# A macaron block with FP4 feed-forward layers: a second version of both FFNs, of the front, of the q/k prelude and of the output projection

### Which function is being tuned?

```python
def fp4_quant_dequant(x):
    xb = x.reshape(shape[:-1] + (shape[-1] // 16, 16))
    scale = jnp.max(jnp.abs(xb), axis=-1, keepdims=True) / 6.0
    scale = jnp.maximum(scale, jnp.float32(1e-12))
    xn = xb / scale
    idx = jnp.searchsorted(_MID, jnp.abs(xn))      # grid 0 .5 1 1.5 2 3 4 6
    q = _GRID[idx] * jnp.sign(xn) * scale
def fp4_linear(x, w):
    return jnp.einsum('bsk,nk->bsn', fp4_quant_dequant(x), fp4_quant_dequant(w))
def ffn(x):                                        # 128 -> 352 -> 128
    h = silu(fp4_linear(x, w_gate)) * fp4_linear(x, w_up)
    return fp4_linear(h, w_down)
x = x + 0.5 * ffn(layernorm(x))
x = x + attention(layernorm(x))                    # 16 heads of 64, biases
x = x + 0.5 * ffn(layernorm(x))
```

### Which lines change?

The quantisation is written anew. The rounding no longer masks the exponent: ScalarE writes |code| times 2^22, VectorE takes its maximum with the magic number, adds the code in the same instruction, and subtracts in a second one. The subtraction for h goes from GpSimd to VectorE, for x from VectorE to GpSimd. The hidden values of the last group are scaled by VectorE. Half of the first normalisation goes to GpSimd, the rounding of x's float16 part to ScalarE. The residues of the q/k/v weights are computed behind FFN 1's groups, not ahead of them. The turning of h is done in two halves, and PSUM banks are dealt out differently, also in the output projection. The order of all engines in the FFNs changes.

```diff
# VectorE, one group's quantisation
-  tensor_reduce(am, src, max, abs);  tensor_scalar(scale, am, 1/6, 1e-12, mult, max);  reciprocal(inv, scale)
-  tensor_scalar(inv, inv, 1.0 - 2.0 ** -22, None, mult)
-  tensor_tensor(codes, src, wide(inv), mult)
-  tensor_scalar(m.bitcast(I32), codes.bitcast(I32), 0x7F800000, None, bitwise_and)
-  tensor_scalar(m, m, 1.0, MAGIC, max, mult)
-  tensor_tensor(codes, codes, m, add)
+def codes_h(g):
+    block_scale(blocks(hbuf), ham[g % 2], hsc[g % 2], hinv[g % 2])     # reduce, scale, reciprocal
+    nc.vector.tensor_tensor(blocks(hq), blocks(hbuf), wide(hinv[g % 2], HB), ALU.mult).then_inc(h_codes, 1)
+def round_h(g):
+    dve.wait_ge(h_abs, g + 1)
+    link(nc.vector.scalar_tensor_tensor(out=tiles(hq, 2), in0=ps[:, 6:8, 0:FF], scalar=MAGIC,
+                                        in1=tiles(hq, 2), op0=ALU.max, op1=ALU.add))
+    nc.vector.scalar_tensor_tensor(out=tiles(hd, 2), in0=ps[:, 6:8, 0:FF], scalar=MAGIC,
+                                   in1=tiles(hq, 2), op0=ALU.max, op1=ALU.subtract).then_inc(h_neg, 1)
...
+def groups(k):
+    for i in range(PAIRS - 1):
+        gate(g0 + i + 1)
+        round_h(g0 + i)
+        if i:
+            residual(g0 + i - 1, i - 1)
+        codes_h(g0 + i + 1)
...
+    round_h(g0 + PAIRS - 1)
+    scale_last(k)
# GpSimd, one group
-  tensor_copy(hsc2, hsc[:, HB:2 * HB]);  tensor_tensor(hd, hq, hm, subtract);  tensor_tensor(hs_, hd, hsc2, mult)
+def scale_h(g):
+    pool.wait_ge(h_neg, g + 1)
+    nc.gpsimd.tensor_scalar(hneg, hsc[g % 2], -SHRINK, 1.0, ALU.mult, ALU.mult).then_inc(h_taken, 1)
...
+    nc.gpsimd.tensor_tensor(hs_, hd, hneg, ALU.mult).then_inc(hq_ready, 1)
# ScalarE, one group
+def abs_h(g):
+    act.wait_ge(h_codes, g + 1)
+    nc.scalar.activation(ps[:, 6:8, 0:FF], tiles(hq, 2), ACT.Abs, scale=2.0 ** 22).then_inc(h_abs, 1)
+def groups(k):
+    for i in range(PAIRS):
+        if i + 2 < PAIRS:
+            silu(g0 + i + 2)
...
+        copy_h(g0 + i, 0)
+        if i + 1 < PAIRS:
+            abs_h(g0 + i + 1)
+        copy_h(g0 + i, 1)
+        if i + 3 < PAIRS:
+            copy_x(g0 + i + 3)
...
# TensorE, one group
-  gate_up(g0 + i + 2);  turn_h(g0 + i);     turn_x(g0 + i + 3, i + 3);  down(g0 + i)
+  gate_up(g0 + i + 2);  turn_h(g0 + i, 0);  turn_x(g0 + i + 3, i + 3);  turn_h(g0 + i, 1);  down(g0 + i)
# the front: VectorE
-  norm(0, 0, T, xn);  quantise(wraw, WALL);  quantise(xn, 2 * D);  quantise(xn[:, 2 * D:], (T - 2) * D);  ffn(0)
+  norm_apply(0, 2, xn)                    # tiles 8 to 15 are normalised by GpSimd
+  codes_x(0, 2)
...
+  gate(0)
+  codes_h(0)
+  dve.wait_ge(ln_done, T // 2)
+  codes_x(T // 2, T)
+  round_x(3, T // 2, T)
+  groups(0)
# behind the output projection: VectorE
-  quantise(...);  ffn(1)                  # for each of the four blocks, then the groups
+  codes_x(4 * b, 4 * b + 4)
+  if b < UNITS - 1:
+      round_x(4 + b, 4 * b, 4 * b + 4)
...
+  gate(PAIRS)
+  codes_h(PAIRS)
+  round_x(7, T - 4, T)
+  groups(1)
# output projection, PSUM banks of a block (b is 0 or 1)
-  pe.wait_ge(ocopy, CREDIT + 2 * UNITS * PAIRS - 1 + b)
-  o = ps[:, 6 - 2 * b + t // 2, (t % 2) * 2 * D:(t % 2 + 1) * 2 * D]
+  pe.wait_ge(ocopy, CREDIT + 2 * UNITS * PAIRS - b)
+  o = ps[:, 4 + 2 * b + t // 2, (t % 2) * 2 * D:(t % 2 + 1) * 2 * D]
```

More of the change, by code:

```diff
@@ L44 @@
 OB = 4
-ROOT = 5
+ROOT = 3
 MAGIC = 1.5 * 2.0 ** 22
 EPS = 1e-5
+FP = FC * P
+SIXTH = (1.0 + 2.0 ** -22) / 6.0
+TINY = 1e-12 * (1.0 + 2.0 ** -22)
+SHRINK = 1.0 - 2.0 ** -22
 CREDIT, DMA_CREDIT, OB_CREDIT = 2, 16, 4
@@ L170, in macaron_kernel @@
         xn, t1, t2 = A(T * D), A(T * D), A(T * D)
-        xs = A(2 * D)
+        xs = [A(2 * D) for _ in range(2)]
+        xm = A(2 * D)
         xs_hi, xs_lo = A(T * D, F16), A(T * D, F16)
         xt = A(4 * P, F16)
[L174 to L181, removed]
+        sil, hbuf, hq, hd = (A(2 * FF) for _ in range(4))
+        hs_ = tiles(A(2 * FP), 2)
+        ht = A(2 * FP)
+        HB = 2 * FF // QB
+        ham, hsc, hinv = ([A(HB) for _ in range(2)] for _ in range(3))
+        hneg, hlast = A(HB), A(HB)
+        WALL = 2 * FP + FF
+        WB = WALL // QB
+        wraw, wdq, wc, wm = (A(WALL) for _ in range(4))
+        wam, wsc, winv = (A(WB) for _ in range(3))
         ps = ctx.enter_context(nc.psum_tensor("ps", [P, 8, 512], F32))
@@ L241, in macaron_kernel, with turn_bank, scaled @@
         HEADS_MAX = H * MXH
+        X_CODES = [[1, 2, 2, 2, 3, 3, 3, 3], [4 + i // 2 for i in range(PAIRS)]]
+        def turn_bank(g, t):
+            return 6 * t if g % PAIRS == PAIRS - 1 else 5
+        def scaled(g):
+            return g - g // PAIRS
         def pool_share(s, last):
@@ L363, in _ @@
         def _(pool):
-            for s in (down_done, ht_ready, res_done, *qk_lo, vlo_done, ot_done,
-                      y_added, pv, ocopy, h_turned, h_taken, hq_ready, h_chain):
+            for s in (*qk_lo, vlo_done, ot_done,
+                      y_added, pv, ocopy):
                 pool.sem_inc(s, CREDIT)
@@ L377, in _, with apply_norm, clear_pad @@
                                     ).then_inc(ident_ready, 1)
+            def apply_norm(n, a, b, dst):
+                pool.wait_ge(rstd_done, n + 1)
+                for t in range(a, b):
+                    nc.gpsimd.tensor_scalar(dst[:, t * D:(t + 1) * D], x[:, t, :], mv[:, t, 0:1], ln_s[:, 5, t:t + 1],
+                                            ALU.subtract, ALU.mult).then_inc(ln_done, 1)
+            def clear_pad(k):
+                nc.gpsimd.memset(hs_[:, :, FF:FP], 0.0).then_inc(pad_h, 1)
+                pool.wait_ge(pad_h, k + 1)
@@ new lines, in scale_x @@
+            def scale_x(k, i):
+                XB = 2 * D // QB
+                n = PAIRS * k + i
+                cols = slice(i * 2 * D, (i + 1) * 2 * D)
+                blocks = lambda a: a.rearrange("p (b c) -> p b c", c=QB)
+                scale = qscale[:, i * XB:(i + 1) * XB].unsqueeze(2).broadcast_to([P, XB, QB])
+                pool.wait_ge(x_codes, X_CODES[k][i])
+                if n:
+                    pool.wait_ge(x_scaled, n)
+                nc.gpsimd.tensor_scalar(xm, t2[:, cols], MAGIC, 1.0, ALU.max, ALU.mult).then_inc(pool_chain, 1)
+                pool.wait_ge(pool_chain, 2 * n + 1)
+                nc.gpsimd.tensor_tensor(xm, t1[:, cols], xm, ALU.subtract).then_inc(pool_chain, 1)
+                pool.wait_ge(pool_chain, 2 * n + 2)
+                if n >= 2:
+                    pool.wait_ge(x_low, n - 1)
+                    pool.wait_ge(x_cast, n - 1)
+                nc.gpsimd.tensor_tensor(blocks(xs[n % 2]), blocks(xm), scale, ALU.mult).then_inc(x_scaled, 1)
@@ L378, in _ @@
+            clear_pad(0)
+            apply_norm(0, T // 2, T, xn)
+            scale_x(0, 0)
+            low_x(0, 0)
+            scale_x(0, 1)
+            scale_x(0, 2)
+            low_x(0, 1)
+            scale_x(0, 3)
+            low_x(0, 2)
             pool.wait_ge(o_in, 16 * 3)
@@ L413, in ffn @@
[L413 to L421, removed]
+            for i in range(PAIRS - 1):
+                scale_h(i)
+                if i + 3 < PAIRS:
+                    low_x(0, i + 3)
+                if i + 4 < PAIRS:
+                    scale_x(0, i + 4)
@@ L479, in _ @@
                 normalise(2 * UNITS - 1, part, PAIRS - 1)
-            ffn(1)
+            pool.wait_ge(scores, PS * PAIRS)
+            clear_pad(1)
+            scale_x(1, 0)
+            for i in range(1, 6):
+                scale_x(1, i)
+                low_x(1, i - 1)
+            low_x(1, 5)
+            for i in range(PAIRS - 1):
+                if 1 <= i < 3:
+                    low_x(1, 5 + i)
+                scale_h(PAIRS + i)
+                if i < 2:
+                    scale_x(1, 6 + i)
         @block.scalar
@@ L507, in ffn, with abs_x @@
-            def ffn(k):
-                g0 = PAIRS * k
[L509 to L518, removed]
+            def abs_x(n, a, b):
+                act.wait_ge(abs_in, n + 1)
+                nc.scalar.activation(t2[:, a * D:b * D], t1[:, a * D:b * D], ACT.Abs, scale=2.0 ** 22
+                                     ).then_inc(abs_out, 1)
@@ L519, in ffn, with low_w @@
+            def low_w(c):
+                act.wait_ge(w_resid, c + 1)
+                b = (1, 3, 6)[c]
+                nc.scalar.activation(w_lo[:, c * E:(c + 1) * E].rearrange("p (b c) -> p b c", b=2),
+                                     ps[:, b:b + 2, :], ACT.Copy, scale=WS).then_inc(wsplit, 1)
+            def groups(k):
+                g0 = PAIRS * k
+                for i in range(PAIRS):
                     if i + 2 < PAIRS:
                         silu(g0 + i + 2)
-                    if k == 0 and i == PAIRS - 1:
-                        square_root(1, 0, T - 2)
@@ L523, in ffn @@
-                    copy_h(g0 + i)
+                    if k == 0 and i + 3 == PAIRS:
+                        load_table(1, ACT.Sqrt)
+                    copy_h(g0 + i, 0)
+                    if i + 1 < PAIRS:
```

(198 more changed lines are left out.)

230 lines of the change are left out of this document (97 added, 133 removed).

### What did one profiled run look like?

One profiled execution on the slowest core, in us unless ns is written; L12 is line 12 of the kernel. 1 busy time (PEld: TensorE's weight loads), 2 busy tenths in 40 slices (PEclk: granted clock), 3 DMA queues, 4 the chain that ended last, 5 costly groups with the idle time before them and its releaser, 6 DMA issues.

```text
span 1287.7 us, 35225 instructions
## 1 busy us (share of the span) xinstructions
PE 1141.3 (89%) x13979; PEld 706.0 (55%) x13979; DVE 1151.6 (89%) x2110; ACT 959.7 (75%) x1264; POOL 759.6 (59%) x879
## 2 busy tenths in 40 slices
PE   3566767799999999999999999999999999998675
PEld 1345222256666666666666666666666666667454
DVE  7897987679999999999999999999999999874996
ACT  2222776578989889898988989888898989667421
POOL 0562003037677767767776777677677767992074
PEclk9697989789999999999999999999999999999887
DMA  4000777532331505233150513315051330000000
GB/s 117 1 1 1 268 286 250 177 75 52 58 78 33 108 3 108 50 61 76 35 108 3 108 49 62 75 36 108 3 108 38 72 72 15 3 2 2 1 13 22
DMA packets 65636, 88.10 MB, mean 68 GB/s; under 512 B 39040, under 2 KB 48192, under 8 KB 65472
## 3 DMA queue, kind: packets, MB, share of 16 engines
q1 hardware_dynamic: 65472, 85.84, 27.2%
HBM read 58.36 MB, written 27.33 MB: 67 GB/s over the span
## 4 chain that ended last, share of the span: by engine, by line
PE 71%; DVE 13%; issue 5%; POOL 4%; ACT 3%; DMA 2%; SPq 1%; POOLq 0%; DVEq 0%; ACTq 0%
PE ps L1113 26%; PE ps L1134 19%; PE ps L1058 10%; PE ps L1138 9%; DVE arena L696 2%; POOL arena L442 1%; ACT arena L569 1%; DVE arena L701 1%; DVE arena L865 1%; PE ps L992 1%; DVE arena L692 1%; DVE arena L698 1%; DVE arena L691 1%; DMA dk_lo<-arena 1%; DVE arena L700 1%
## 5 line engine op out<-in xcount | busy, mean ns | idle before, releaser
L850 DVE TENSOR_TENSOR arena<-arena 128x768 f16<-128x768 f32 (+1 forms) x512 | 570.4, 1116 | 12.5 <-ACT arena L586 12.5
L586 ACT ACTIVATE arena<-ps 128x1024 f32<-128x1024 f32 x512 | 522.7, 1028 | 43.9 <-PE ps L1113 37.0
L442 POOL TENSOR_TENSOR arena<-arena 128x256 f16<-128x256 f32 (+1 forms) x512 | 344.1, 674 | 296.2 <-ACT arena L586 296.2
L1134 PEld LDWEIGHTS ps<-arena 128*128 128x128 bf16 x4096 | 358.9, 97 | 113.6 <-issue 73.0
L1113 PE MATMUL ps<-arena 64*128 64x512 f16 x3328 | 408.6, 378 | 0.0
L1134 PE MATMUL ps<-arena 128*128 128x129 f16 x4096 | 399.6, 222 | 3.5 <-POOL arena L442 3.3
L831 DVE CUSTOM_DVE_ANT_0 arena<-ps,arena 128x512 f32<-128x512 f32 x512 | 351.6, 687 | 55.4 <-PE ps L1068 50.8
L1138 PE MATMUL ps<-arena 128*128 128x65 f16 x4096 | 389.2, 193 | 0.3 <-issue 0.3
L569 ACT ACTIVATE arena<-ps 128x512 f32<-128x512 f32 x512 | 305.2, 596 | 80.4 <-PE ps L1058 75.8
L1138 PEld LDWEIGHTS ps<-arena 128*128 128x128 f16 x4096 | 362.9, 98 | 0.5 <-issue 0.5
L1113 PEld LDWEIGHTS ps<-arena 64*128 64x128 f16 x3328 | 164.4, 95 | 163.4 <-issue 2.8
(11 more groups left out here) (120 smaller groups left out, 1054.3 us busy)
## 6 DMA issues: line engine op xcount, KB each, us to landing
arena<-q_hi SPq DMA_DIRECT2D x64, 256.0 KB, 5.2
v_all<-arena SPq DMA_DIRECT2D x16, 516.0 KB, 2.6
arena<-v_all SPq DMA_DIRECT2D x16, 516.0 KB, 9.9
arena<-dk_hi SPq DMA_DIRECT2D x32, 256.0 KB, 4.1
arena<-q_lo SPq DMA_DIRECT2D x32, 256.0 KB, 6.0
arena<-dk_lo SPq DMA_DIRECT2D x32, 256.0 KB, 6.6
q_hi<-arena SPq DMA_DIRECT2D x8, 512.0 KB, 2.6
q_lo<-arena SPq DMA_DIRECT2D x8, 512.0 KB, 2.6
```

Of the source, the lines that this page charges most:

```text
L442: nc.gpsimd.tensor_tensor(pl[:, r, 0:n], pf[:, r, 0:n], pf[:, r, 0:n].bitcast(BF16)[:, 1::2], ALU.subtract).then_inc(split_p, 1)
L586: nc.scalar.activation(pf[:, s % RING, :].rearrange("p (b c) -> p b c", b=2), ps[:, 2 * (s % 2):2 * (s % 2) + 2, :], ACT.Exp, scale=DK ** -0.5
L850: nc.vector.tensor_tensor(pl[:, r, n:2 * QW], pf[:, r, n:2 * QW], pf[:, r, n:2 * QW].bitcast(BF16)[:, 1::2], ALU.subtract).then_inc(split_ ...
L1134: nc.tensor.matmul(o, pf[:, r, cols].bitcast(BF16)[:, 1::2], vt, start=(k == 0 and i == 0 and q % 2 == 0), stop=False, skip_group_check=True)
```

### What were the times without the change?

| | |
|---|---|
| median of 3 runs (lowest to highest) | 1291.68 us (1289.66 to 1291.93) |
| the profiled execution | 1289.57 us, span 1287.7 us |
| busy: TensorE, VectorE, ScalarE, GpSimd | 1141.3, 1151.6, 959.7, 759.6 us |
| 80 to 120 us (in FFN 1): VectorE, TensorE, ScalarE, GpSimd busy | 37.06, 23.41, 10.10, 16.09 us of 40 |
| 1220 to 1240 us (in FFN 2): the same | 18.98, 13.46, 5.68, 13.44 us of 20 |
| granted TensorE clock in these two stretches | 0.81, 0.84 |

### What was predicted before the run?

The prediction took VectorE to bound both FFN stretches. Its terms, 19 + 8 - 3 + 3 + 4 + 2 - 1 = 32 us saved, gave 1259 us, range 1245 to 1272.

### What happened to the run time?

The edit saved 2.5% of the run time.

| | before | after |
|---|---|---|
| median (lowest to highest), 4 runs each | 1291.38 us (1289.66 to 1291.93) | 1259.01 us (1254.67 to 1260.59) |
| profiled execution, span | 1289.57, 1287.7 us | 1260.4, 1258.6 us |

The ratio is 0.9754, with a 95% interval of 0.9735 to 0.9772: 32 us less, where 32 was forecast.

The account below looks back on a forecast made before the run.

Parts of the forecast that it names:

- the one named first: Both FFN stretches: VectorE is the bound, its own instructions filling nearly all of the 7.92 us a group.
- The pace of a group: FFN groups: three passes leave VectorE, one subtraction comes, net some 0.8 us; 6.6 us for 7.8, 19 us over 16 groups.
- this wait may shrink: FFN groups: VectorE's shared time with GpSimd, where a 44-element scale takes 0.775 us, may shrink; no separate size given.
- The round trip: FFN groups: two rounding passes, GpSimd's scaling, half a turn, a copy and the Abs on ScalarE, estimated at 6.4 us.
- Its way to a slower kernel: FFN groups: round trip through four engines, GpSimd and TensorE slow, costs 8.2 us a group, makes 1296 us; slower 0.02.
- The front: Ahead of FFN 1: x saves 6 us, weights 2, normalising 3; new waits for the weights' turn give back about 3.
- this term of 3 us: Ahead of FFN 1: half of 16 normalising passes at 0.368 us go from VectorE to GpSimd, gaining 3 us.
- The ends of the FFNs: Last group of each FFN: GpSimd's subtraction of 1.64 us and its scaling leave the path, 2 us each.
- The start of the second FFN: Second FFN: its first gate comes before the last rounding, some 2 us earlier.

### Why was the prediction right?

The predicted 1259 us was measured, 1259.01. The main cause is the one named first: in the FFN groups (two token tiles each, eight groups in each FFN) VectorE's own work set the pace, the change shortened it, and a group lasts 5.94 us in place of 7.92. That the forecast is met to the microsecond is luck, for some terms of its sum were too large and some too small.

**The pace of a group: right in kind, larger than said.** The prediction took 6.6 us in place of 7.8. In steady state it is 5.94 in place of 7.92; over five groups of each FFN the mean went from 7.63 to 6.21 and from 7.76 to 6.26. VectorE's busy time in a steady group went from 7.16 to 5.67 us, in two parts.
- Passes: the exponent mask, the scaling of the magic number and the correction of the inverse scale cost 0.53, 0.53 and 0.19 us where GpSimd leaves them alone, together 1.25. The subtraction taken over from GpSimd costs 0.89. Net 0.36; the prediction had some 0.8, from mean lengths that hold the stretch beside GpSimd.
- Sharing: the mask (0.87, against 0.53 alone), the 44-element scale (0.78 to 0.40) and the product with the inverse scale (1.27 to 0.89) had been stretched beside GpSimd by 1.1 us in all. The prediction said only that this wait may shrink; it was the larger part. The kernel before shows it too: its group from 90.69 to 97.89 us, which had no x left to split beside it, had the mask and the product unstretched and took 7.20 us.

Both parts were tried. With the mask and the scaling put back on VectorE the kernel took 1277.32 us, 18 more, with 1.1 us more per group where GpSimd had nothing else beside them and 1.8 where it split x. With one more 704-element pass on GpSimd that nothing waited for it took 1275.09 us, 16 more; about half of that is the product, stretched from 0.89 to a mean of 1.39 us, and the scale. The other half came with a lower TensorE clock (0.59 to 0.78) in about every second group.

In the second FFN GpSimd has less to do beside VectorE: in five groups it worked 26.03 of 38.8 us before and 13.45 of 32.6 after. In the first FFN it is not less busy, 25.29 of 38.0 us before and 21.65 of 29.6 after in five groups; there it matters whose passes are stretched. The two rounding passes took 0.88 to 0.89 us wherever they were used, also with GpSimd busy beside them; they read one operand from PSUM, where ScalarE puts the absolute value. VectorE's product now starts first, and GpSimd's pass of 256 elements that starts 0.17 us behind it takes 1.64 us where it took 1.07 in the front. This agrees with the Trainium skill, "SBUF — State Buffer", section "Who interferes with whom": a VectorE instruction with two inputs in SBUF contends with a GpSimd instruction that reads SBUF, and one with at most one such input outside the two-port modes doesn't. Of the two-port modes, which the section says a `tensor_scalar` can enter, it says that whoever issues first blocks the other for the whole instruction. The trace has that too: the 44-element scale, a `tensor_scalar`, starts at 61.28 us beside a GpSimd product that runs from 60.25 to 61.64 and ends at 61.68, after 0.40 us; it took 0.19 in the second FFN's first group of the kernel before, where GpSimd had nothing running.

**The round trip as a second limit: right that there is one, wrong in path and size.** The prediction put the trip over rounding, GpSimd's scaling, half a turn, a copy and the Abs at 6.4 us. The trip that the trace shows as the limit is another: VectorE's maximum, scale, inverse and product, then the Abs (0.58 us until the copy takes over), ScalarE's second copy of the turned h (0.48), the down product (1.62), and VectorE's addition, 5.94 us in all. VectorE waits 0.18 us for the down product in each steady group, and the trace shows no wait for the Abs there. So VectorE's own instructions, which filled the group before, now take 0.18 us less than the trip; the two limits nearly coincide. With the Abs taken out of the trip and the mask and scaling put back on VectorE, VectorE waited for nothing in the steady groups, and they grew by 1.1 us. The prediction's sizes for rounding (1.81 measured against 1.8) and for GpSimd's scaling (1.70 against 1.7, from 65.88 to 67.58 us) were right. Its way to a slower kernel doesn't add up: 8.2 us in place of 7.8 costs 6 us in 16 groups, against 13 us of other gains, which makes some 1285 us and not 1296.

**The front: a little less than said.** Fewer passes on x and on the weights and half of the normalising were to bring 8 + 3 - 3 = 8 us. VectorE's first gate pass (gate by up of group 0) comes 10.6 us earlier, but half of the quantisation of x was moved behind it; at the gate pass of group 1 it is 7.3, and at VectorE's addition of group 0's down product to x, which has the same VectorE work ahead of it in both kernels, 6.4. With the eight normalising passes put back on VectorE the gate pass of group 1 came 2.7 us later, so this term of 3 us was sized well. The time of that kernel, 1259.39 us, doesn't show it; one group at the low clock in the changed kernel's second FFN is worth as much.

**The ends of the FFNs: right in size.** Two times 2 us were forecast, since GpSimd's subtraction and scaling leave the last group's path. From the addition of group 5 (of 0 to 7) to ScalarE's first copy of a q projection it takes 24.0 us in place of 27.0, from the addition of group 13 (of 8 to 15) to the end 15.9 in place of 17.8: 4.9 us in all. (From the last gate pass nothing seems gained, 28.2 against 27.8 and 18.7 against 18.6, but the rounding of the group before, 1.8 us, stands behind that pass only since the change.) In the first FFN the residues of the q/k weights lie in the same stretch, on the chain of waits; what they cost alone was not tried.

**The new order: worth some 4 us.** With the rounding put straight behind the product that it needs, VectorE waited 1.23 us for the Abs and a group took 0.63 us more; the kernel took 1263.07 us. So the removed passes and the sharing bring most of the gain of the groups, and the staggered order a small part.

**The start of the second FFN: right by its mark.** 2 us were forecast; from the last addition of the output projection to the second FFN's first gate pass it takes 7.4 us in place of 9.4. At the addition of that group's down product only 0.6 us of it are left in this execution, since that addition waited 1.50 us for a down product in a group with a granted clock of 0.59.

The terms, by the profiled executions and the additions of the groups' down products: to group 0 6.4 us, five groups in the first FFN 7.1 (38.16 to 31.07), its end 3.0, to the addition of group 8 0.6, five groups in the second FFN 7.5 (38.79 to 31.29), its end 1.9. The remaining 2.6 us lie in the attention and the projections around it, for which nothing was forecast: 1081.8 us before, 1077.1 to 1080.3 in the five kernels with the change; the cause stays open. These two executions differ by 29.1 us, the medians by 32. So front, groups and start gave less than the 8 + 19 + 2 us forecast, the ends a little more than 4, and an unforeseen stretch added 2.6: errors that cancel brought the sum near, and the last microseconds are the spread of the runs.

### What carries over to other kernels?

Where VectorE sets the pace and GpSimd works beside it, count an instruction at its length without the neighbour, and look for the stretch beside it in the rows of one shape: here the stretch was 1.1 us of a 7.9 us group, and a pass with an operand in PSUM never had it. A pass that nobody waits for can still cost 16 us in 1259 if it stretches passes that set the pace. When the busiest engine's work shrinks, read the chain of waits again: here a round trip over three engines stood only 0.18 us above VectorE's own time, so by this trace a further cut of the gate or the rounding could gain no more than that per group. And compare stretches between marks that have the same work ahead of them: from the last gate pass the ends seemed to gain nothing, from the additions of the down products they gained 4.9 us.

### What was not expected of the hardware?

GpSimd's pass with two operations on constants was slower than its passes over two tensors. In the front of the changed kernel its maximum and multiplication by constants over 256 elements took 1.07 us at the least, the subtraction of two tensors of that size 0.72 and a product 0.62; a plain copy of 1024 elements took 1.03. Eight normalising passes over 128 elements took 8.18 us on GpSimd, 1.02 each, where VectorE took a mean of 0.40.

TensorE's granted clock was higher in the changed kernel's first FFN: 0.96 in the five groups from gate 2 to gate 7 before, 1.00 after, with 24.61 us busy of 38.0 and 23.10 of 29.6. With the extra GpSimd pass it was at 0.59 in one group (a mix of its levels of 2.4 and 1.2 GHz) and at 1.00 in the next.
